# Gate and up products in plain fp32 instead of three rounded products, and the router weights spread by DMA

### What does this kernel compute?

```
x = x + conv_block(layernorm(x))          # per batch: projection, conv, softplus, scan over 16 states, out projection
t = layernorm(x)                          # tokens (256, 128) of each batch
logits = t @ router_w.T                   # 16 experts
w = softmax(top2(logits)); combine[token, expert] = w or 0
for e in range(16):
    hid = silu(t @ gate_w[e]) * (t @ up_w[e])       # 128 -> 256
    out += combine[:, e] * (hid @ down_w[e])        # 256 -> 128
x = x + out
```

### Which lines change?

1. `W_hi`/`W_lo` and all their splits are gone; `Wg` and `Wu` are loaded by one 2 MB DMA each and used as plain fp32. Gate and up are two plain fp32 matmuls each. `tn_hi`, `tn_lo` and the rounding of the scaled tokens are gone.
2. ACT writes `CE` (16 rows, already halved) to DRAM, and `spread_gate` is now a DMA on ACT's queue: one row pair broadcast to 128 partitions into a ring of three buffers `Gs`.
3. `scale_tokens` is one POOL multiply for a pair, in the place of POOL's `split_scaled`, but behind `scan_input` in its iteration.
4. Of piece 16 DVE keeps the reciprocal; POOL does the cast of the indices, the second weight, four compare-and-multiply instructions and the add. The add of 1 goes to ACT. Piece 19 is gone, pieces 17 of `BESIDE_STEPS` move by one slot.
5. The opening is reordered on DVE, ACT and SP: for batches 1 to 3 `bc_rows`, `bc_rest` and `round_bc` come later, partly behind the first scans; `put_rows(1..3)` move too.

```
-            def product(o, w_hi, w_lo, hi, lo, name, first=True, last=True):
-                t.matmul(o, w_hi, hi, start=first, stop=False)
-                t.matmul(o, w_hi, lo, start=False, stop=False)
-                o_ = t.matmul(o, w_lo, hi, start=False, stop=last)
 (gate)
-                    product(bank[gate_bank(n)][:, f * T:(f + 1) * T], W_hi[0][:, e, ws], W_lo[0][:, e, ws],
-                            tn_hi[:, b, :], tn_lo[:, b, :], "g_r" if f == FH - 1 else None)
+                    o = t.matmul(bank[gate_bank(n)][:, f * T:(f + 1) * T], Wg[:, e, f * P:(f + 1) * P], tn[:, b, :],
+                                 start=True, stop=True)
+                o.then_inc(S["g_r"], 1)
...
 (GpSimd)
-            split_rest(0)
...
-            for c in range(1, CHUNKS_W):
-                split_rest(c)
+            def back(i, b):
+                if i == 16:
+                    pool.wait_ge(S["topi_r"], BLK * (b + 1))
+                    g.tensor_copy(topf[:], topi[:, :, 0:2]).then_inc(S["topf_r"], 1)
+                    pool.wait_ge(S["topf_r"], b + 1)
+                    pool.wait_ge(S["w0_r"], b + 1)
+                    g.tensor_tensor(w01[:, :, 1:2], e1[:], w01[:, :, 0:1], ALU.mult).then_inc(S["w1_r"], 1)
+                    pool.wait_ge(S["w1_r"], b + 1)
+                    for j in range(2):
+                        for i_ in range(BLK):
+                            g.tensor_scalar(oh[b][:, j, i_, :], iota_e[:, i_, :], topf[:, i_, j:j + 1],
+                                            w01[:, i_, j:j + 1], ALU.is_equal, ALU.mult).then_inc(S["ow_r"], 1)
+                    pool.wait_ge(S["ow_r"], 2 * BLK * (b + 1))
...
+                    g.tensor_tensor(combine[:], oh[b][:, 0], oh[b][:, 1], ALU.add).then_inc(S["ce_r"], 1)
+            def scale_tokens(pr):
+                b = 2 * pr // E
+                pool.wait_ge(S[f"Gs_in{pr % G_RING}"], 16 * (pr // G_RING + 1))
                 if pr >= 2:
                     pool.wait_ge(S["up_r"], 2 * (pr - 1))
...
+                g.tensor_tensor(xs[:, pr % 2, :].rearrange("p (e t) -> p e t", t=T),
+                                tn[:, b:b + 1, :].broadcast_to([P, 2, T]),
+                                Gs[:, pr % G_RING, :].rearrange("p (e t) -> p e t", t=T), ALU.mult).then_inc(S["xs_r"], 1)
...
 (ScalarE)
+                    a.activation(CE[:, b, :], bank[R][0:E, 0:T], ACT.Copy, scale=0.5).then_inc(S["ceh_r"], 1)
+                    act.wait_ge(S["ceh_r"], b + 1)
+                    act.dma_start(CE_far[b].rearrange("g (e t) -> (g e) t", t=T), CE[:, b, :])\
+                        .then_inc(S[f"ce_far{b}"], 16)
+            def spread_gate(pr):
+                b, i = divmod(pr, E // 2)
+                if i == 0:
+                    act.wait_ge(S[f"ce_far{b}"], 16)
+                if pr >= G_RING:
+                    act.wait_ge(S["xs_r"], pr - G_RING + 1)
+                act.dma_start(Gs[:, pr % G_RING, :], CE_far[b, i:i + 1, :].broadcast_to([P, N]))\
+                    .then_inc(S[f"Gs_in{pr % G_RING}"], 16)
...
 (VectorE, end of the opening)
+            for b in range(BATCH):
                 positive(b)
                 magnitude(b)
+                if b == 0:
+                    bc_rows(0)
             factor_1(0)
             factor_2(0)
...
+            for d in range(2):
+                bc_rest(d)
+                if d:
+                    bc_rows(d)
+                    dve.wait_ge(S["brow_r"], d + 1)
+                dve.wait_ge(S["bcl_r"], d + 1)
+                edge = bank[d][:].rearrange("p (q t) -> p q t", t=T)[:, :, 0:1]
+                v.memset(edge, 0.0).then_inc(S["da0"], 1)
+            bc_rows(2)
...
 (TensorE, before the first step)
-            keep_warm(8, 7)
```

254 lines of the change are left out of this document (68 added, 186 removed).

### What did one profiled run look like?

How to read it: one execution, slowest core, us unless ns; L and a number is a source line. 1 busy time by engine, 2 the same in 40 slices (tenths; PEclk the granted TensorE clock), 3 DMA queues, 4 the chain that set the end, 5 groups by cost and what they waited for, 6 DMA issues and landing times. The chain is left out here.

```text
span 344.4 us, 4597 instructions
## 1 busy us (share of the span) xinstructions
PE 289.8 (84%) x1456; PEld 212.3 (62%) x1456; DVE 282.1 (82%) x447; ACT 171.4 (50%) x256; POOL 198.5 (58%) x183
## 2 busy tenths in 40 slices
PE   8967659977984788997688889976989889999996
PEld 6734513323431366776476677764779789889885
DVE  2899498999799488999979999998887568666763
ACT  3799155552553236785234376933434673343331
POOL 4869998886463064987758678874771121221220
PEclk9998965998999699999969999988899999999999
DMA  8903964343342001222111312210000000000000
GB/s 275 337 2 109 260 184 139 124 132 112 115 136 75 22 32 62 72 80 89 58 36 51 105 48 73 84 61 0 2 0 18 0 2 0 1 17 0 2 1 17
DMA packets 17112, 25.23 MB, mean 73 GB/s; under 512 B 2496, under 2 KB 7616, under 8 KB 17088
## 3 DMA queue, kind: packets, MB, share of 16 engines
q1 hardware_dynamic: 16944, 24.39, 22.3%
q10 hardware_dynamic: 144, 0.55, 0.5%
HBM read 24.14 MB, written 0.79 MB: 72 GB/s over the span
## 5 line engine op out<-in xcount | busy, mean ns | idle before, releaser
L505 ACT ACTIVATE dt<-bank,cst 128x512 f32<-128x512 f32 x64 | 44.0, 688 | 101.8 <-PE bank L902 101.6
L324 POOL TENSOR_TENSOR ring<-dtx,ring 128x512 f32<-128x512 f32 x64 | 82.1, 1290 | 19.2 <-DVE ring L634 18.7
L634 DVE TENSOR_TENSOR_SCAN ring<-bank,ring 128x512 f32<-128x512 f32 x64 | 77.8, 1215 | 7.6 <-POOL ring L324 5.4
L336 POOL TENSOR_TENSOR xs_lo<-xc,xs_hi 128x512 fp32r<-128x512 f32 x32 | 40.9, 1279 | 72.6 <-ACT xs_hi L499 72.6
L460 ACT ACTIVATE bank<-dt,cst,A 128x510 f32<-128x510 f32 x64 | 49.7, 777 | 47.5 <-DVE ring L634 46.5
L900 PE MATMUL bank<-xs_hi,Wu_hi 128*128 128x256 f32 x128 | 41.9, 327 | 23.5 <-DVE zs L734 12.4
L330 POOL TENSOR_TENSOR y<-y,ring 128x512 f32<-128x512 f32 x30 | 38.7, 1291 | 35.5 <-DVE ring L645 35.5
L724 DVE SCALAR_TENSOR_TENSOR dt<-dt,bank 128x512 f32<-128x512 f32 x64 | 43.6, 682 | 15.7 <-ACT dt L505 15.5
L900 PE MATMUL bank<-tn_hi,Wg_hi 128*128 128x256 f32 x128 | 48.9, 382 | 0.0
L775 PE MATMUL bank<-C_rows,sel 64*128 64x512 f32 x64 | 34.2, 535 | 17.0 <-DVE ring L645 15.5
L645 DVE TENSOR_TENSOR ring<-ring,bank 128x512 f32<-128x512 f32 x62 | 41.6, 671 | 6.6 <-PE bank L775 6.5
(11 more groups left out here) (135 smaller groups left out, 515.5 us busy)
## 6 DMA issues: line engine op xcount, KB each, us to landing
ring<-B_far SPq DMA_DIRECT2D x128, 128.0 KB, 3.0
stage_buf<-up_w SPq DMA_DIRECT2D x8, 256.0 KB, 6.4
ring<-gate_w SPq DMA_DIRECT2D x6, 256.0 KB, 5.3
par<-params ACTq DMA_DIRECT2D x1, 533.5 KB, 4.2
X<-x SPq DMA_DIRECT2D x2, 256.0 KB, 4.7
xm<-gate_w SPq DMA_DIRECT2D x2, 256.0 KB, 5.8
out<-X SPq DMA_DIRECT2D x4, 128.0 KB, 1.7
B_far<-B_rows SPq DMA_DIRECT2D x4, 64.0 KB, 2.9
```

What stands on the lines that cost most here:

```text
L324: g.tensor_tensor(u[:, k % 3], dtx[:, k // NS, :], Bs[:, k % B_RING], ALU.mult).then_inc(S["u_r"], 1)
L336: g.tensor_tensor(xs_lo[:, pr % 2, :], xs, xs_hi[:, pr % 2, :].bitcast(F32), ALU.subtract)\
L505: a.activation(th[n % 2], bank[gate_bank(n)][:], ACT.Tanh, scale=0.5, bias=zero).then_inc(S["th_r"], 1)
L634: v.tensor_tensor_scan(h[:, k % 3], bank[da_bank(k)][:], u[:, k % 3], 0.0, ALU.mult, ALU.add)\
```

### How long did it take before?

| | |
|---|---|
| median of 3 runs | 349.1 us (345.41 to 350.11) |
| profiled execution, its own time | 346.35 us |
| its span in the trace | 344.4 us |
| mean granted TensorE clock | 0.941 of full |
| TensorE busy | 289.8 us (84%), 1456 matmul records |
| VectorE busy | 282.1 us (82%), 447 |
| GpSimd busy | 198.5 us (58%), 183 |
| ScalarE busy | 171.4 us (50%), 256 |
| DMA moved | 25.23 MB |

### What was predicted before the run?

DVE was taken to bound the steps beside items, TensorE the rest from 253.5 us. Opening -5.5, steps 0 to 31 -5.5, beside items -18, items alone +0.5 sum to -28.5; forecast 319 us, range 306 to 337.

### What happened to the run time?

New time over old: 0.947, so faster.

The changed kernel takes 329.14 us (median of 4 runs, 328.81 to 329.9) against 347.77 us (345.41 to 350.11) for the kernel before on the same chip: ratio 0.947, interval 0.939 to 0.954. That is 18.6 us or 5.3% less. The forecast was 319, 28.5 us less. The sign and the range held; a third of the gain didn't come. The question of the runs is where those 10 us are.

What follows compares the result with a forecast made beforehand.

Steps and rivals of the forecast that it cites:

- TensorE's two prices: Gate and up products: 0.69 us each becomes 0.86, an item 2.35 becomes 2.59, so more TensorE time.
- The opening: Before and just behind the first scan: POOL's splits go, first scan near 36; -5.5 us, bounds -3.5 and -7.
- Steps 0 to 31: Steps up to the first item: -2.4 DVE work, +1.3 wait for POOL, -4.4 at first item; -5.5 us.
- The seam: At the first item, batch 0's reciprocal to scan 32: 13.5 us becomes about 9, -4.4.
- TensorE one state sum and a gate product (2): Work listed between reciprocal and scan 32: 2 us for TensorE, within about 9 us in all.
- Steps beside items: Scans running beside items: POOL sets the pace, 3.1 us an item, 57.2 a batch; -18 us, bounds -25 and -11.
- wrong if a pair of items takes over 6.6 beside scans: Sign against the forecast, beside scans, where two items were expected in 6.2 to 6.4 us.
- Items alone: Last part, after the scans: TensorE's longer products against fewer waits, 2 to 3 us left; +0.5 us, bounds -1.5 and +6.
- The first, late small operations and broadcast at every batch: Rival: POOL's small operations and the broadcast come late at every batch; 14 us, time 333; chance 0.25.
- The second, that TensorE's longer items keep DVE's freed time from use: Rival beside items: TensorE's items, chain and waits keep the pair near 6.9 us; 338, up to 345; chance 0.08.
- The third, the pause at POOL's first compare-and-multiply: Rival: one long pause on POOL, bounded by 6.2 us; time 325; chance 0.04.
- The fourth, the half clock beside the scans: Rival: TensorE falls to half clock beside the scans and after; time 356, slower; chance 0.05.

Runs made afterwards that it cites:

- the combined version: Changed kernel with C row from 128 partitions, two up banks, earlier transposes, down weights in 16 pieces; 320.62 us, ratio 0.924 to the kernel before.

### Why was the prediction right in sign and too high in gain?

**TensorE's two prices** held. Plain fp32 matmuls of 256 columns took 0.43 us and an item in the last part 2.59.

**The opening**, -5.5, was right to 0.3 us: scan 16 started 5.7 us earlier (75.28 to 69.54). The first scan started at 35.07, forecast 36, with 0.32 us idle instead of 5.42; the B row behind the Wd load cost 1.56, just over its bound of 1.5. Some of this closeness is luck: of eight other profiled executions whose code is the same up to the first scan, six had it at 35.1 to 35.2 and two at 37.0 and 37.3.

**Steps 0 to 31** had two halves. The steps themselves came to -0.6 where -1.1 was forecast; five of the runs above with the same code there took 32.7 us for (16) to (31) instead of 35.6, at a granted clock of 0.95 to 1.00 instead of 0.88, so this row is known to 3 us only. DVE's wait behind POOL's small operations at step 30 was 2.03 us, forecast 1.3: POOL's four compare-and-multiply operations took 0.41 each, and with the others the chain ran from 99.83 to 102.09, 2.26 us where the forecast had 1.6. The seam failed: from the reciprocal to scan 32 it took 14.3 us (99.53 to 113.85), not 9, against 13.5 before. The step of the forecast that failed is the list of what has to run in between. It gave each operation its own duration and left out its place in the queue. "TensorE one state sum and a gate product (2)": from 105.26, when weighed states were there again, TensorE had a C row, a state sum, the transposes, another C row and two more state sums ahead of the gate product, at a granted clock of 0.50 until 108, and the gate product started 6.15 us later. "ACT its table load": it stood behind the broadcasts, which waited for `CE`, and `CE` waited for the transposes in TensorE's queue. Both ended at 112.5, and the tanh, the gate and scan 32 came behind. "up(0) can start about 10 after the reciprocal" failed in the same way: it started at 114.92, 15.4 after. The transfers were not the surprise, Gs 3.3 us in the median and the copy out 1.4, where the forecast had up to 3.0 each; the 6.4 us between the combine weights and their copy were.

**Steps beside items** failed most: 62.1 us a batch where the sum said 57.2.

- The pace was said to be POOL's, 16 x 3.1. It wasn't, and the forecast's own sign says so, "wrong if a pair of items takes over 6.6 beside scans": plain pairs took up to 6.8, and the average over a batch was 7.8. POOL was busy 50.06 of 62.00, and taking the scaling off it altogether changed nothing there (120.2 against 120.6).
- TensorE's sum was too low. With 0.62 for the C row its item is 3.21 and a batch 16 x 3.21 + 3.3 = 54.7 us; the forecast's was 16 x 2.8 + 3.3 = 48.1. The 0.22 was read from columns, twice the 0.115 of a 256-column matmul, and not from the starts of what stood ahead of and behind a C row. It is what the row costs from 128 partitions (0.23); from 64 it costs 0.39 more. This is the term that was mis-sized, and it hid that TensorE's sum was above POOL's.
- DVE's own 5.90 a pair was right (2.91 an item measured). Its extra work was 53.53 - 16 x 2.91 = 7.0 us, forecast 4.3.
- ScalarE's table loads weren't in the sum at all; about 3 us for two batches is what the run without them gives.
- The sum took the slowest engine and added what exceeds it. With three engines within 0.3 us of each other (TensorE 3.21, POOL 3.1, DVE 2.91) and one up bank between TensorE and DVE, each engine's extra piece becomes the others' wait. DVE's waits grew from 3.2 to 7.7 us in fifteen steps.

How the single prices add up isn't settled: from scan 33 on the edits that relieve one engine bring 1.7 (C row), 3.3 (bank), 3.0 (tables) and 4.3 us (half the products), each alone; the C row and the bank together brought 3.9. They overlap. Some of that is waits that several edits shorten, and some is TensorE's clock, which falls to half where an edit leaves it to wait longer for POOL's combine weights (2.55 and 3.36 us); the two shares are not told apart.

**Items alone** were forecast at +0.5 with 2 to 3 us of waits left. No wait was left on TensorE, which is the term that was off, and the part from 253.5 to 344.4 before (90.9 us) became 238.0 to 327.6 (89.6).

**The rivals.** The first, late small operations and broadcast at every batch, was partly what happened at the first item and, with 1.6 us (waits of 1.34 and 0.23 ahead of two scans), at each later batch; its 14 us were too much, since POOL never waited more than 0.61 us for a broadcast at the start of a later batch. The second, that TensorE's longer items keep DVE's freed time from use, had the mechanism for a part of the 9 us that failed, and leaving out half of two products gave back 5.3; the pair it named at 6.9 came out at 6.4 to 6.8 beside plain items (3.53 and 2.91; 3.65 and 3.13). I gave it 0.08. The third, the pause at POOL's first compare-and-multiply, did not come:

```profile
99.83 0.20 POOL L300 TENSOR_TENSOR w<-e,w 128x2 f32<-128x2 f32 x1 [3.46 <-DVE w L658]
100.12 1.64 POOL L304 TENSOR_SCALAR chk<-iota_e,topf,w 128x16 f32<-128x16 f32 x4
```

There is no room for 6 us between 99.83 and 101.76. This is against the rule of the Trainium skill (GPSIMD Engine Reference, section 2.1 Instruction dispatch: about 6 us more at the first call to a freshly loaded kernel) as applied here; the form was part of the code that GpSimd had from the start, or its loading was over by then, which no run tells apart. The fourth, the half clock beside the scans, did not come either: 1.00 in both batches, where the kernel before had 0.95. It is close by, though. It came in the run with small operations on DVE, behind two waits of 2.0 us, and for 2 to 5 us at the same place with two up banks and in the combined version, behind 2.55 and 3.36 us. (Its price of 356 took 204 us for the two parts; the forecast's own terms, 224.3 - 18 + 0.5, make 206.8, and so 353.)

So the sign, the opening and the last part rest on the mechanism that was named. Of the middle the size was half right, and the engine that was to set its pace was the wrong one.

### What carries over to other kernels?

Before calling one engine the pace, write the sum of an item for every engine, with the distances between starts of consecutive instructions and not with columns times a rate; where two sums are within 10% of each other, expect the handshakes between them (a bank that is read by one before the other may write) to cost a good part of what you hoped to win; here 4.5 us of waits came for 8.7 us of work saved. The price of placing small operations that several engines wait for is the stall of everyone behind them, not their busy time: 10 us here, for about 2 us more of busy time a batch. Relieving TensorE lengthens its waits, and look whether the next products still run at full clock. For a seam, follow each queue in order: an operation is as late as whatever stands ahead of it.

### What was unexpected in the hardware?

- A 64-row matmul between 128-row ones costs TensorE 0.62 us, and the same product with 128 rows, half of them zeros, 0.23.
- On DVE, beside POOL, a product of 128x2 took 1.18 us and a compare-and-multiply of 128x16 0.70; on POOL the latter took 0.41.
- Two waits of 2.0 us on TensorE, 0.39 us of work between them, were followed by three products at half clock, 5.4 us (234.97 to 240.36) where 2.8 is normal (227.28 to 230.06). Behind single waits of 2.55 and 3.36 us the products were slow too.
- A transfer of 2 MB in one piece cost the B rows queued behind it 1.56 to 1.58 us of scan time, at either of two places; in 16 pieces between them there was no such wait.
